# Products of the identity in TensorE's waits between the expert search and the first gathered rows

### What does this kernel compute?

```python
def _L1_ffn_ref(x, Wg, W1, W2, W3):
    b, t, c = x.shape                     # 8, 256, 128
    e = Wg.shape[0]                       # 8 experts
    n = b * t
    capacity = max(1, int(CAPACITY_FACTOR * n / e))     # 256
    x_flat = x.reshape(n, c)
    scores = (x_flat @ Wg.T).T
    top_vals, token_idx = jax.lax.top_k(scores, capacity)
    token_w = jax.nn.softmax(top_vals, axis=-1)
    xg = x_flat[token_idx]
    h = jax.nn.silu(jnp.einsum('eic,ehc->eih', xg, W1)) * jnp.einsum('eic,ehc->eih', xg, W3)
    y = jnp.einsum('eih,ech->eic', h, W2) * token_w[..., None]
    out = jnp.zeros_like(x_flat).at[token_idx.reshape(-1)].add(y.reshape(-1, c))
    return out.reshape(b, t, c)
```

### What does the change do?

After the search, TensorE multiplies the fp32 identity by itself: once before it waits for the ranks, 15 times after it has turned them, and 14 times after it has spread the token numbers. The products go to banks of PSUM that nothing reads them from.

```diff
+            def keep_busy(ps, n):
+
+                for _ in range(n):
+                    mm(ps[:, 0:P], ident[:, :], ident[:, :], start=True, stop=True)
+
             pe.wait_ge(pick_ready, 3)
             mm(t_ps[:, 144:145], blockf[:, :], g[:, 20:21], start=True, stop=True)
             mm(t_ps[:, 148:149], below[:, :], cum[:, P - 1:P], start=True, stop=True).then_inc(pick_psum, 1)
@@
             pe.wait_ge(pick_ready, 4)
             mm(t_ps[:, 152:153], below[:, :], cum[:, P - 1:P], start=True, stop=True)
             mm(t_ps[:, 160:160 + E], ones[:, :], g[:, 24:24 + E], start=True, stop=True).then_inc(pick_psum, 1)
+            keep_busy(st_ps[1], 1)
             pe.wait_ge(pick_ready, 5)
             tr(t_ps[:, 256:384], pos[:, :], ident[:, :]).then_inc(pick_psum, 1)
+            keep_busy(st_ps[1], 15)
 
             pe.wait_ge(hot_tiles, 3)
             for c in range(NT):
@@
             for u in range(2):
                 ins = mm(st_ps[1][:, S * u:S * u + S], spread[:, u, :], idpair[:, :, :, :], start=True, stop=True)
             ins.then_inc(idspread_psum, 1)
+            keep_busy(st_ps[0], 14)
```

### What does the profiler show before the change?

One profiled execution on the slowest core, in us unless ns is written; L12 is line 12 of the kernel. 1 busy time (PEld: TensorE's weight loads), 2 busy tenths in 40 slices (PEclk: granted clock), 3 DMA queues, 4 the chain that ended last, 5 costly groups with the idle time before them and its releaser, 6 DMA issues.

```text
span 556.0 us, 11031 instructions
## 1 busy us (share of the span) xinstructions
PE 432.0 (78%) x3571; PEld 263.9 (47%) x3571; DVE 368.8 (66%) x1437; ACT 285.6 (51%) x722; POOL 281.6 (51%) x638
## 2 busy tenths in 40 slices
PE   2465888888879989898999999898999855248780
PEld 1243324444555646465564646454443543238770
DVE  5941777888878796978778786776851288624341
ACT  2112136777737585856666574666676566102210
POOL 8154644654637567665647465545117200045874
PEclk9999999999989999999999999999999965558777
DMA  7003432442340424232332324133900040001332
GB/s 185 20 23 102 113 97 53 112 117 67 108 139 17 119 67 124 60 95 61 96 89 67 88 69 114 33 87 88 257 3 2 2 151 2 0 24 30 43 38 20
DMA packets 49609, 41.47 MB, mean 75 GB/s; under 512 B 4792, under 2 KB 44176, under 8 KB 49552
## 3 DMA queue, kind: packets, MB, share of 16 engines
q1 hardware_dynamic: 45558, 38.39, 25.2%
q0 software_dynamic: 2816, 2.10, 2.8%
q10 hardware_dynamic: 1178, 0.27, 0.2%
HBM read 24.59 MB, written 15.76 MB: 73 GB/s over the span
## 4 chain that ended last, share of the span: by engine, by line
PE 42%; DVE 28%; POOL 9%; ACT 9%; issue 7%; DMA 4%; POOLq 0%; SPq 0%; ACTq 0%; DVEq 0%
PE pv_ps L1128 7%; DVE mx L1519 6%; PE st_ps L1113 5%; PE work_ps L1193 5%; ACT probs_all L827 4%; PE st_ps L1100 4%; DVE junk L1523 3%; POOL out L726 3%; DMA out<-zT_all,ids 3%; PE score_ps L1087 3%; PE work_ps L1040 2%; PE work_ps L1067 2%; PE work_ps L1025 2%; DVE zm L1577 1%; PE work_ps L1055 1%
## 5 line engine op out<-in xcount | busy, mean ns | idle before, releaser
L827 ACT ACTIVATE probs_all<-st_ps 128x512 f32<-128x512 f32 x256 | 143.1, 594 | 46.9 <-PE st_ps L1113 46.1
L1523 DVE CUSTOM_DVE_ANT_0 junk<-score_ps,mask 128x256 bf16<-128x256 f32 x256 | 94.4, 418 | 41.8 <-PE score_ps L1087 41.3
L1087 PE MATMUL score_ps<-stk_all 48*128 48x256 bf16 x512 | 92.4, 288 | 12.5 <-DVE mx L1519 10.5
L1519 DVE TENSOR_REDUCE mx<-score_ps 128x2 f32<-128x512 f32 x128 | 83.6, 678 | 25.3 <-PE score_ps L1087 24.3
L1113 PE MATMUL st_ps<-stk_all 51*128 51x256 bf16 x512 | 82.4, 275 | 8.4 <-ACT probs_all L827 7.4
L1128 PE MATMUL pv_ps<-probs_all,vx 128*18 128x256 f32 x1024 | 67.7, 382 | 0.0
L1113 PEld LDWEIGHTS st_ps<-stk_all 51*128 51x128 bf16 x512 | 36.9, 95 | 50.2 <-issue 26.6
L1087 PEld LDWEIGHTS score_ps<-stk_all 48*128 48x128 bf16 x512 | 35.1, 96 | 31.3 <-DVE mx L1519 23.2
L1100 PE MATMUL st_ps<-mbias,identb 128*128 128x512 bf16 x128 | 43.0, 384 | 8.5 <-ACT probs_all L827 6.2
L618 POOL TENSOR_SCALAR shift<-mv_all 128x2 f32<-128x2 f32 x40 | 9.5, 237 | 54.9 <-DVE mv_all L1398 54.3
L781 ACT ACTIVATE z_all<-x_all,shift,inv_root 128x128 f32<-128x128 f32 x64 | 27.9, 490 | 17.8 <-POOL shift L621 17.7
(11 more groups left out here) (356 smaller groups left out, 999.6 us busy)
## 6 DMA issues: line engine op xcount, KB each, us to landing
stk_all<-kscr SPq DMA_DIRECT2D x32, 192.0 KB
stk_all<-qscr SPq DMA_DIRECT2D x32, 192.0 KB
hotw<-hotscr SPq DMA_DIRECT2D x8, 512.0 KB, 4.3
kscr<-kparts SPq DMA_DIRECT2D x16, 192.0 KB, 2.1
qscr<-qparts SPq DMA_DIRECT2D x16, 192.0 KB, 2.1
kscr<-kparts SPq DMA_DIRECT2D x16, 128.0 KB, 2.1
qscr<-qparts SPq DMA_DIRECT2D x16, 128.0 KB, 2.1
ctx_in<-in_ctx SPq DMA_DIRECT2D x8, 128.0 KB, 3.4
```

The source lines that it names most:

```text
L827: act.activation(probs[n % 12][:, :, :], st_ps[n % 2][:, :], ACT.Exp, scale=SCALE).then_inc(exp_done, 1)
L1087: ins = mm(score_ps[n % 2][:, S * i:S * i + S], qst[k % 3][r0:r0 + MROW, t, P * qt:P * qt + P], kst[k % 3][r0:r0 + MROW, t, :], start=True ...
L1519: dve.tensor_reduce(mx[k % 2][:, qt, 2 * pair:2 * pair + 2], s2, AX.X, ALU.max).then_inc(s_maxed, 1)
L1523: ins = dve.tensor_tensor_reduce(junk[m % 2][:, i, :], s2[:, i, :], mask[:, qt, :], 1.0, -3.0e38, ALU.mult, ALU.max, mx[k % 2][:, qt, h:h ...
```

### How fast was the old version?

| what | before |
|---|---|
| time, median of 3 runs | 558.2 us (557.01 to 560.8) |
| profiled execution: its own time, span | 557.79 us, 556.0 us |
| mean granted TensorE clock of the span | 0.928 of full |
| TensorE busy, share of the span | 432.0 us, 78% |
| DVE busy | 368.8 us, 66% |
| GpSimd busy | 281.6 us, 51% |

### What was expected?

The prediction took the half-clock chain from the search's end to the first gathered rows to lie on the path setting the end. Gains of 2.1 us (chain) and 0.6 us (units) made 2.7 us less: 555.5 us, range 552.8 to 557.7.

### Did it help?

The edit hardly moved the run time (-0.47%).

| | before | after |
|---|---|---|
| time, median of 20 runs each | 559.98 us (556.84 to 564.26) | 557.25 us (553.77 to 561.94) |
| ratio, 95% interval | | 0.9953 [0.9934, 0.9972] |
| profiled execution: its own time, span | 557.79 us, 556.0 us | 557.17 us, 555.4 us |
| mean granted TensorE clock of the span | 0.928 | 0.943 |

The kernel is faster by 2.7 us, 0.5%. Single executions differ by more than that, so the two profiled spans, 0.6 us apart, must not be subtracted as a whole. The stretch behind the change can be. Here is TensorE's timeline of the kernel after, from the first filler on: start, length (us), operation, and the idle time before it (L1338, L1343 and L1365 answer to the earlier trace rows; L1321 is the filler).

A forecast was written before the change was run, and what follows sets the result against it.

The forecast's parts named there:

- That it lies on the path: Between the search's end and the first gathered rows: the chain of TensorE, DVE and GpSimd all sets the kernel's end.
- The landing of a scatter: GpSimd's scatters behind the first units: a landing of 4.78 us holds up the next; an earlier start passes to the end.
- The first term: Token-number matmuls and the two spreading them: at full clock 3.60 us becomes about 1.8, 0.61 about 0.3; 2.1 us gained.
- The second term: First units after the gather: 0.6 us for units still running fast, though the clock mostly falls before the rows arrive.
- The case with one chance in eight: Clock holds until the rows: first two units and the waiting scatter gain about 3 us more, 552.5 us; one in eight.
- The strongest way to no gain: In both waits: identity products don't raise the clock, fillers overrun the waits by a tenth or two; 558.5 us.

### Why the prediction held, and which of its terms did not

The forecast was 555.5 us against 558.2, 2.7 us less. Measured were 557.25 us against 559.98, also 2.7 us less, ratio 0.9953 [0.9934, 0.9972]. The kernel before, run more often, turned out 1.8 us higher than its first three runs, and the time after with it. That 2.7 met 2.7 is in part luck: of the two terms of the sum, 2.1 and 0.6 us, the traces show 1.87 us for the first and nothing for the second.

**The main cause** is the clock of 18 matmuls. In the kernel before, the granted clock was 0.50 from 450 us on, through the search and the wait in which DVE makes the one-hot tiles, and so also for the matmuls that turn these into token numbers. With the 15 products of the identity in that wait, the granted clock rose to 1.00 after some 4.7 us, before those matmuls began: 3.60 us became 1.92 and 0.61 became 0.39. The gather was issued 1.87 us sooner after the search (17.95 us against 19.82). With the second filler, the 14 products issued while the rows are fetched, left out, it was 17.97 us; with only six products in the first wait and none in the second the clock stayed at 0.50 and it was 19.85 us. With only the 14 products behind the chain, the clock happened to rise near the end of the 16 matmuls, and the two behind them took 0.39 us with no product ahead. So it is not the busy instructions that help, but the clock that they leave behind.

**That it lies on the path** was right. The gather waits for the token numbers and everything behind waits for the gather; the stretch from the gather to the end did not grow (62.8 us against 63.2). The landing of a scatter, 4.78 us, which the prediction named as what holds up the next, did so ahead of the third scatter in the kernel before, where GpSimd waited 1.39 us for it; in the kernel after GpSimd went on there without such a wait, in gaps of about 0.30 us. From the third scatter to the end all six kernels took 43.4 to 43.8 us, so what that scatter gains reaches the end.

**The first term, 2.1 us for the 18 matmuls at full clock, was slightly large.** It halved both lengths, 3.60 and 0.61 us; they fell by 1.68 and 0.22 us, and the chain by 1.87 in all.

**The second term, 0.6 us for units that still run fast, was wrong.** The prediction saw the hole: the 14 products behind the chain, counted as if at half clock, last only 3.29 us at full clock and leave 2.73 us idle. It saw the clock fall in it. But it hoped for a part of the first units at full clock, and none had it: the clock fell 2.4 us after the last product, later than the 1.6 us read from the trace before, and still 0.4 us ahead of the first turn. Leaving the 14 out changed the stretch behind the gather by 0.1 us (62.9 against 62.8). The clock even came back later than before, near 505.4 us, 9.9 us after the first turn against 8.1, and the second scatter came 14.82 us after the first gather instead of 14.07; the third came no later, as the wait for a landing ahead of it was gone. What stands behind the remaining 0.8 us of the measured 2.7 is not shown: the interval reaches from 1.6 to 3.7 us, so 1.87 us fits by itself, and the stretch from the gather to the end varied between 62.4 and 63.2 us among five kernels whose first two units all ran at half clock.

**The case with one chance in eight, a clock that holds until the rows, did not come** in the profiled execution, but its price was judged well. The prediction gave 3 us more for it. With 26 products instead of 14 the clock stayed at 1.00 over the first units, a unit took 1.9 us instead of 3.1, and in the trace the stretch from the gather to the end was 3.7 us shorter, 59.1 us. The kernel took 554.99 us, against 559.43 for the kernel before and 557.81 without any second filler, so by the medians it is 2.8 us.

**The strongest way to no gain**, that products of the identity don't raise the clock, did not happen: 0.50 turned into 1.00 in the midst of them.

The Trainium skill, in TensorE: Matmul & The Clock Gate, section "What's actually happening", says that half rate is the default state and that activity releases it. The traces agree: 0.50 through a chain with waits in it, 1.00 once the products filled one. The Trainium skill, in the same page's section "HAM oscillation — how this bites in real kernels", says that a kernel whose work waits for DMA between tiles can start every tile cold, at half rate. The trace agrees here too: after the wait of 2.73 us the first two units ran at 0.50, and with that wait filled at 1.00.

### What carries over to other kernels?

Where a serial chain leaves TensorE waiting ahead of work on the critical path, filling the wait with products that nobody reads can pay, if the wait is long enough for the clock to rise and the work behind it long enough to gain: here a wait of 6.4 us bought 1.9 us from 4.2 us of matmuls. Count the filler in time at the clock that it will have, not at the one it finds: 14 products counted at half clock filled little more than half of the next wait and gained nothing that the traces show, 26 filled it and gained 3.7 us in the trace, 2.8 in the medians. When the gain is smaller than the spread of the runs, cut the traces at two marks around the change and compare the stretches: here the chain took 17.95, 17.96 and 17.97 us in three kernels that share it, while executions of the kernel before differ by up to 7.4 us. Such a trace is one execution, so the medians should bear it out.

### What did the runs show of the hardware that I had not expected?

How fast the clock falls varied: in the kernel before it fell 1.6 us after the last work in one place (515.77 us), with the first filler alone 1.7 us after the last matmul of the chain (491.08), in the kernel after 2.4 us after the last product, and with the second filler alone near 501.6 us, 2.8 us after it. Behind holes of 3.3, 2.7 and 2.6 us (before, after, second filler alone) the next unit began, or went on after its turn, at half clock; behind one of 1.63 us in the kernel before it went on at 1.00.

The rise varied too. In the kernel before, the units started at 495.7 us and the clock came back at about 503.8, 8 us later, with short waits of 0.37 us for ScalarE in each of the first two units; in the kernel after the same took 9.9 us. Counted from the end of the last wait it was 4.2 and 6.0 us, in the first filler 5.0 us (4.7 from its 15 products on), and with the second filler alone 3.6 us from the start of the 16 matmuls, behind a wait of 6.43 us. What makes it vary, and whether the short waits delay it, these runs do not settle.
